# Reordering side work around the scans of a state-space layer

### What does this kernel compute?

```python
xs, z = jnp.split(jnp.einsum('blc,ec->ble', u, W_in), 2, axis=-1)
xc = silu(sum(xp[:, k:k + L, :] * conv_w[:, k] for k in range(d_conv)) + conv_b)
dbc = jnp.einsum('bld,ed->ble', xc, W_x)          # dt (6), B (16), C (16)
delta = softplus(jnp.einsum('blr,dr->bld', dt, W_dt) + b_dt)
dA = exp(delta[..., None] * A)
dBu = delta[..., None] * Bm[:, :, None, :] * xc[..., None]
h = dA_t * h + dBu_t                               # a scan over the 4096 tokens
y = einsum('bdn,bn->bd', h, C_t)
y = (ys + xc * D) * silu(z)
out = einsum('bld,cd->blc', y, W_out)
```

### Which lines change?

VectorE waits for the decays of blocks 0 and 1 before its first scan, and for that of block 2 before its third. ScalarE signals them apart, copies the last state column in place of GpSimd, and copies delta 0 at state 9 and no longer at 10. VectorE makes dx 0 ahead of the scans of state 10. GpSimd makes its inflow ahead of the product with C. TensorE does the skip product ahead of the dbc product, and v's block 1 ahead of accumulating pair 1. The rest of the edit is the vector of ones that goes with GpSimd's copy.

```diff
@@ VectorE, scan
-                dve.wait_ge(decay_ready, u + 1)
+                dve.wait_ge(decay_ready, u * 2 + 1)
                 dve.wait_ge(inflow_ready, u + 1)
                 for j in range(JB):
                     if j == DVE_J:
-                        if i in (10, 11, 12) and prepare:
+                        if i in (11, 12) and prepare:
                             to_dx(n + 1, i - 10)
                         dve.wait_ge(inflow_2_ready, u + 1)
+                        dve.wait_ge(decay_ready, u * 2 + 2)
@@ VectorE, body
+                    if i == 10 and not last:
+                        to_dx(n + 1, 0)
                     scan(n, i, not last)
@@ ScalarE
+            def save_carry(n, i):
+                act.wait_ge(state_ready, (n * N + i + 1) * JB)
+                settle(act)
+                s_.copy(carry[:, 1, i, :], state[:, i % STATES, :, T - 1]).then_inc(carry_saved, 1)
@@ ScalarE, decay_of
-                ins.then_inc(decay_ready, 1)
+                    if j > 0:
+                        ins.then_inc(decay_ready, 1)
@@ ScalarE, body
-                    if i == 5 and not last:
-                        silu_of_gate(n + 1)
-                    if i in (10, 11, 12) and not last:
-                        to_delta(n + 1, i - 10)
+                        if i == 5:
+                            silu_of_gate(n + 1)
+                        if i in (9, 11, 12):
+                            to_delta(n + 1, max(i - 10, 0))
                     if i < N - 1:
                         decay_of(n, i + 1)
                     elif not last:
                         decay_of(n + 1, 0)
+                    save_carry(n, i)
@@ GpSimd, body
                     pool.wait_ge(state_ready, (u + 1) * JB)
-                    g_.tensor_tensor(carry[:, 1, i, :], state[:, i % STATES, :, T - 1], ones[:],
-                                     ALU.mult).then_inc(carry_saved, 1)
+                    settle(pool)
+                    if i < N - 2:
+                        inflow_of(n, i + 2)
+                    elif not last:
+                        inflow_of(n + 1, i + 2 - N)
                     pool.wait_ge(carry_saved, u + 1)
                     settle(pool)
                     pool.wait_ge(c_loaded[i % C_SLOTS], (n * (N // C_SLOTS) + i // C_SLOTS + 1) * 32)
                     g_.tensor_tensor(state[:, i % STATES, :, :], state[:, i % STATES, :, :],
                                      c_all[:, i % C_SLOTS, :].unsqueeze(1).to_broadcast([128, JB, T]),
                                      ALU.mult).then_inc(part_ready, 1)
-                    if i < N - 2:
-                        inflow_of(n, i + 2)
-                    elif not last:
-                        inflow_of(n + 1, i + 2 - N)
@@ TensorE, body
                     if i == 5:
+                        skip(n)
                         if not last:
                             project_dbc(n + 1)
-                        skip(n)
                         accumulate(n, 0)
                         if not last:
                             project_v(n + 1, 0)
                     if i == 6:
-                        accumulate(n, 1)
                         if not last:
                             project_v(n + 1, 1)
+                        accumulate(n, 1)
```

More of the change, by code:

```diff
@@ L1032, in mamba_layer @@
         carry = sb("carry", [128, 2, N, JB])
-        ones = sb("ones", [128, JB])
         ident = sb("ident", [128, 128])
@@ L1550, in _ @@
             g_ = nc.gpsimd
-            g_.memset(ones[:], 1.0).then_inc(newton_ready, 1)
-            pool.wait_ge(newton_ready, 1)
             def variances(m):
@@ L1560, in refine @@
                 pool.wait_ge(guess_ready, m + 1)
-                steps = m * 5 + 1
+                steps = m * 5
                 g_.tensor_tensor(newton[:], guess[:], guess[:], ALU.mult).then_inc(newton_ready, 1)
```

### What did one profiled run look like?

How to read it: one execution, slowest core, us unless ns; L and a number is a source line. 1 busy time by engine, 2 the same in 40 slices (tenths; PEclk the granted TensorE clock), 3 DMA queues, 4 the chain that set the end, 5 groups by cost and what they waited for, 6 DMA issues and landing times. The chain is left out here.

```text
span 9654.6 us, 161394 instructions
## 1 busy us (share of the span) xinstructions
PE 7598.1 (79%) x38534; PEld 3976.5 (41%) x38534; DVE 7692.3 (80%) x10371; ACT 6139.3 (64%) x10118; POOL 6212.5 (64%) x5957
## 2 busy tenths in 40 slices
PE   7999999999665777777777777777777777777666
PEld 5777777777442232323223232322323232232244
DVE  4555555554895888888888888888888888888899
ACT  3544444444675766766666676666667666666577
POOL 0111101111684888888888888888888888888788
PEclk9999999999766888888888888888888888888776
DMA  2120221201232444444444444444444444444332
GB/s 38 37 40 14 40 40 27 40 14 26 84 97 80 134 128 138 125 139 129 134 136 128 138 125 139 129 134 136 128 138 125 139 129 134 136 128 136 100 96 93
DMA packets 759614, 977.48 MB, mean 101 GB/s; under 512 B 295737, under 2 KB 394810, under 8 KB 759450
## 3 DMA queue, kind: packets, MB, share of 16 engines
q1 hardware_dynamic: 759450, 975.39, 36.2%
HBM read 664.61 MB, written 109.05 MB: 80 GB/s over the span
## 5 line engine op out<-in xcount | busy, mean ns | idle before, releaser
L1311 DVE TENSOR_TENSOR_SCAN mamba_state<-mamba_ps,mamba_carry,mamba_inflow 128x512 f32<-128x512 f32 x3072 | 3733.9, 1266 | 340.4 <-ACT mamba_ps L1451 339.5
L1602 POOL TENSOR_TENSOR mamba_state<-mamba_state,mamba_c_all 128x1536 f32<-128x1536 f32 x1024 | 3525.1, 3442 | 188.1 <-POOL mamba_carry L1597 188.1
L1451 ACT ACTIVATE mamba_ps<-mamba_spread,mamba_a_neg 128x512 f32 (+1 forms) x3072 | 1972.2, 682 | 709.2 <-DVE mamba_state L1311 701.5
L1691 PE MATMUL mamba_ps<-mamba_state,mamba_fold 128*64 128x512 f32 x6144 | 1630.4, 630 | 102.3 <-POOL mamba_state L1602 102.0
L482 POOL COPY conv_staged<-conv_wide 64x240 f32 x640 | 286.9, 448 | 2108.7 <-PE conv_ps L506 1709.8
L1295 DVE TENSOR_TENSOR mamba_inflow<-mamba_spread,mamba_ps 128x1024 f32<-128x1024 f32 x1024 | 1250.3, 1221 | 156.8 <-DVE mamba_state L1311 50.0
L1581 POOL TENSOR_TENSOR mamba_inflow<-mamba_spread,mamba_b_all 128x512 f32<-128x512 f32 x1024 | 1303.2, 1273 | 2.3 <-DMA mamba_spread<-mamba_raw 2.3
L1645 PE MATMUL mamba_ps<-mamba_u_t,mamba_w_taps 96*64 96x512 f32 x2304 | 887.2, 736 | 302.2 <-ACT mamba_u_t L1387 213.2
L408 ACT ACTIVATE conv_slope<-conv_ps,conv_coef 128x500 f32<-128x500 f32 x960 | 730.7, 768 | 573.6 <-PE conv_ps L515 527.2
L283 DVE TENSOR_TENSOR conv_poly<-conv_ps,conv_slope 128x500 f32<-128x500 f32 x960 | 647.7, 678 | 536.8 <-ACT conv_slope L408 534.9
L1691 PEld LDWEIGHTS mamba_ps<-mamba_state,mamba_fold 128*64 128x64 f32 x6144 | 483.7, 144 | 1160.7 <-issue 897.5
(11 more groups left out here) (128 smaller groups left out, 11027.4 us busy)
## 6 DMA issues: line engine op xcount, KB each, us to landing
mamba_b_all<-bc_rows SPq DMA_DIRECT2D x2048, 128.0 KB, 2.8
mamba_c_all<-bc_rows SPq DMA_DIRECT2D x2048, 128.0 KB, 2.8
mamba_spread<-mamba_raw SPq DMA_DIRECT2D x768, 256.0 KB, 4.0
mlp_tok<-x SPq DMA_DIRECT2D x256, 192.0 KB, 2.4
conv_raw<-in_x SPq DMA_DIRECT2D x16, 1536.0 KB, 15.6
conv_image<-in_x SPq DMA_DIRECT2D x32, 768.0 KB, 9.1
x<-conv_image SPq DMA_DIRECT2D x32, 768.0 KB, 7.4
x<-mlp_result SPq DMA_DIRECT2D x128, 192.0 KB, 1.9
```

The source lines that it names most:

```text
L1311: v.tensor_tensor_scan(state[:, i % STATES, j, :], ps[:, DECAY_BANK + j, :], inflow[:, i % 2, j, :], start, ALU.mult, ALU.add).then_inc(st ...
L1451: ins = s_.activation(ps[:, DECAY_BANK + j, :], spread_of(n, i % 2, 0)[:, j, :], ACT.Exp, scale=a_neg[:, j, i // 2:i // 2 + 1])
L1602: g_.tensor_tensor(state[:, i % STATES, :, :], state[:, i % STATES, :, :], c_all[:, i % C_SLOTS, :].unsqueeze(1).to_broadcast([128, JB, T] ...
L1691: ins = t.matmul(ps[64 * b:64 * b + 64, j, :], fold[:], state[:, (pair * 2 + b) % STATES, j, :], start=False, stop=pair == N // 2 - 1)
```

### How long did it take before?

| what | value |
|---|---|
| median of 3 runs | 9658.5 us (9658.06 to 9674.27) |
| the profiled execution, its time | 9656.46 us |
| the profiled execution, its span | 9654.6 us |
| VectorE busy, TensorE, GpSimd, ScalarE (share of the span) | 80%, 79%, 64%, 64% |
| VectorE scan, 128x512 (L1311), 3072 of them | mean 1266 ns |
| VectorE inflow, 128x1024 (L1295), 1024 | mean 1221 ns |
| GpSimd product with C, 128x1536 (L1602), 1024 | mean 3442 ns |
| GpSimd inflow, 128x512 (L1581), 1024 | mean 1273 ns |
| GpSimd copy of the last column, 128x3 (L1597), 1024 | mean 197 ns |
| ScalarE decay, 128x512 (L1451), 3072 | mean 682 ns |
| VectorE idle ahead of the scans, for the decays, all 64 chunks | 339.5 us |

### What was predicted before the run?

It took VectorE to set the pace in the scan layer. Terms of 4.5, 1.0, minus 0.8 and 0.5 us per chunk summed to 5.2 us in 63 chunks, 328 us less, for 9,330 us, between 9,220 and 9,450.

### What happened to the run time?

Faster: a run takes 3.2% less time than it did.

The kernel after takes 9,347.5 us (median of 4 runs, 9,343.48 to 9,356.32) against 9,660.9 us before (median of 4): a ratio of 0.9676 (95% interval 0.9661 to 0.969), 313 us less. Its profiled execution has a span of 9,341.3 us. VectorE is now busy 82% of the span, TensorE 79%, ScalarE 67%, GpSimd 65%. VectorE's busy time hardly moved (7,692.3 to 7,684.8 us); what went is idle time ahead of its scans.

What follows compares the result with a forecast made beforehand.

Steps and rivals of the forecast that it cites:

- TensorE's order: On TensorE, skip product ahead of dbc product: v up to 5 us earlier, 4.5 us per chunk counted with the decays.
- The split decays: Ahead of VectorE's scans: releasing two decays alone gives 0.6 us more per chunk, within the 4.5 us.
- Delta 0 one state earlier: ScalarE's delta copy: TensorE waits less for dx, plus 1.0 us per chunk; ScalarE waits for the delta sum, minus 0.8.
- GpSimd's shorter cycle: On GpSimd: its cycle loses the 0.2 us copy and 0.2 us behind it, giving VectorE about 0.5 us per chunk.
- v term: ScalarE's wait for v, made by TensorE: v comes earlier, a gain of 4.5 us per chunk.
- the other terms: Per chunk: plus 1.0 us for early delta 0, minus 0.8 for ScalarE's wait, plus 0.5 from GpSimd's cycle.

### Why was the prediction right in its sum, and which steps missed?

The forecast was 9,330 us, 9,220 to 9,450; measured were 9,347.5 us. In each chunk TensorE makes the dbc product (xc times W_x, for the next chunk) and out of it v, which ScalarE waits for ahead of its next decays. The skip product (xc times D, for the chunk at hand) needs none of this, but stood between the dbc product and v.

- **The cause.** The forecast put most of the gain, 4.5 of 5.2 us per chunk, on TensorE's order: with the skip product ahead of the dbc product, v comes earlier and ScalarE's next decays no longer hold VectorE. This is the main cause, and it is shown: the kernel before with this one line moved takes 9,339.74 us, 321 us less, where the whole change gives 313, and VectorE's wait for decays fell from 243.9 to 26.3 us in 4,400 us.
- **Its size.** The 4.5 us had 0.6 us for decays released apart in them. The order alone gave 5.1 us: the skip's 2.9 us left the way to v, and the dbc product, expected near 3.1 us, took 2.8 at a granted clock of 1.00, where it had taken 4.8 us on average at 0.50 to 0.65. The forecast had read 5.4 us for it off one chunk.
- **The split decays** are worth 35 us by themselves, 0.6 us per chunk as counted. But with the skip first alone only 26.3 us in 4,400 us were left of decay waits, and 24.0 with the whole change, so the two do not add up: both shorten the same wait.
- **Delta 0 one state earlier** was put at plus 1.0 us per chunk for a shorter wait for the delta copies, and minus 0.8 for ScalarE's wait ahead of the next decays. TensorE's wait for dx, 4.5 us per chunk, gave way to one of 174.4 us in 49.6 chunks, 3.5 each, for terms that ScalarE makes, as the forecast said. VectorE's wait for delta copies fell from 3.1 to 2.1 us per chunk; but with delta 0 alone put back to state 10 it was 124.2 us in 50 chunks, 2.5 each, so some 0.4 us of it go with this step. That kernel took 9,333 us, no slower than the whole change. That the gain of the step stays ahead of its cost is not borne out.
- **The step that failed** is the 0.5 us per chunk for GpSimd's shorter cycle, with ScalarE's copy of the last state column fitting into its waits. GpSimd's cycle did not pace the kernel before: GpSimd waited 526.9 us in 4,400 us for VectorE's scans. The copy by ScalarE and GpSimd's new order cost 43 us by themselves; with them taken out of the whole change the kernel took 9,325 us, 23 us less, though the intervals just overlap. By themselves they went with a slower dbc product (5.4 against 4.8 us per chunk); why is open, and no run parts the copy from the new order. In the whole change a wait arose that the forecast did not follow, as ScalarE's copy did not fit in: GpSimd's product with C waited 236.4 us in 4,400 us for it, SyncE's DMAs came late behind that product, and VectorE waited 44.2 us for rows of B.

So the sum came out close partly by luck: a v term larger than forecast, 5.1 us per chunk for 4.5, made up for the other terms, forecast at 0.7 together, of which nothing came, and GpSimd's had the wrong sign. The rest of the change, beside the moved line, is worth about minus 8 us by the medians; the intervals overlap, so no more is said than that it brings nothing.

### What carries over to other kernels?

Look in the wait that ends last for work on the releasing engine that does not depend on what it waits for, and do that work in the engine's idle time: here one moved line took both the work and a slow clock off the path. When several edits shorten one wait, price them against what the largest leaves. When a small operation is moved to another engine, follow its new lateness through every in-order queue behind it, the one that issues DMAs too.

### What did the runs show of the hardware?

In the kernel before, the same six matmuls of the dbc product behind the same 3.8 us of TensorE's idle time took 4.2 us in 24 of 47 chunks, at a granted clock of about 0.65 on average, and 5.4 us in 23, at 0.50; VectorE's wait followed (3.85 and 5.35 us in two of them). Moving a copy of 0.18 us from GpSimd to ScalarE, with GpSimd's two operations swapped, went with 5.4 us in every one of 46 chunks, behind 4.0 us of idle time, which comes to some 38 us of the kernel's time; an effect of that size between two kernels can be this one. With the skip product run in the gap, and TensorE idle for at most 1.7 us ahead of it, the six matmuls took 2.8 us throughout. Issuing four DMAs of 256 KB, which lay out delta and dx for the next chunk, took SyncE 3.4 to 3.65 us, so that three rounds of them with the loads between all but filled its queue from 6014.7 to 6035.1 us.
